# Column attention in 128x32 products, with the fifth block's diagonal spread by GpSimd and four chunks of the next x loaded early

**Profile.** How to read it: one execution, slowest core, us unless ns; L and a number is a source line. 1 busy time by engine, 2 the same in 40 slices (tenths; PEclk the granted TensorE clock), 3 DMA queues, 4 the chain that set the end, 5 groups by cost and what they waited for, 6 DMA issues and landing times.

```text
span 4380.0 us, 148075 instructions
## 1 busy us (share of the span) xinstructions
PE 3821.9 (87%) x59712; PEld 2801.0 (64%) x59712; DVE 2626.8 (60%) x4845; ACT 1714.2 (39%) x3365; POOL 549.5 (13%) x344
## 2 busy tenths in 40 slices
PE   6999899899988888889888888798887989877778
PEld 3687479459757774577745777457774677755555
DVE  4276248427625885258852688426883278767877
ACT  3244234324423553234532444324442244434444
POOL 0041023004101220022200222002210022100000
PEclk9999999999999999999999999999999999987997
DMA  7214322621434777347772577725776167699999
GB/s 242 79 50 134 112 82 62 204 71 52 151 104 145 229 228 252 91 145 229 228 261 66 166 232 231 237 63 186 230 229 231 37 213 229 211 325 338 372 359 323
DMA packets 571282, 813.14 MB, mean 186 GB/s; under 512 B 67873, under 2 KB 406785, under 8 KB 570625
## 3 DMA queue, kind: packets, MB, share of 16 engines
q1 hardware_dynamic: 356864, 515.44, 37.2%
q10 hardware_dynamic: 213760, 288.39, 18.8%
HBM read 499.65 MB, written 288.36 MB: 180 GB/s over the span
## 4 chain that ended last, share of the span: by engine, by line
PE 45%; DVE 21%; issue 15%; DMA 7%; ACT 7%; DVEq 1%; ACTq 1%; POOL 0%; SPq 0%; POOLq 0%
PE lo L443 11%; PE hi L443 8%; DVE zbuf L714 7%; PE hi L410 6%; ACT rbuf L862 6%; DVE pdiag L690 6%; PE lo L473 5%; DMA xa<-x 4%; PE hi L414 4%; PE hi L577 3%; PE hi L496 3%; PE hi L500 3%; DMA out<-t_main 3%; DVE t_main L761 2%; DVE nmax L680 2%
## 5 line engine op out<-in xcount | busy, mean ns | idle before, releaser
L847 ACT ACTIVATE prob<-lo,nmax 128x160 f32<-128x160 f32 x1600 | 530.1, 401 | 741.7 <-DVE nmax L680 741.7
L363 POOL TENSOR_TENSOR qdiag<-q_img,signed_quarter 128x640 f32<-128x640 f32 x320 | 533.4, 1668 | 1409.4 <-PE lo L473 1409.3
L523 PE MATMUL hi<-zc,wout 97*128 97x320 f32 x1600 | 552.4, 448 | 150.0 <-DVE zbuf L714 145.5
L443 PE MATMUL lo<-v_img,wconv 32*32 32x320 f32 (+8 forms) x16128 | 498.1, 519 | 121.3 <-issue 71.0
L473 PE MATMUL lo<-k_img,qdiag 128*128 128x160 f32 x3200 | 529.3, 314 | 34.5 <-POOL qdiag L363 32.1
L443 PEld LDWEIGHTS lo<-v_img,wconv 32*32 32x32 f32 x16128 | 329.0, 106 | 285.6 <-issue 223.2
L473 PEld LDWEIGHTS lo<-k_img,qdiag 128*128 128x128 f32 x3200 | 463.2, 197 | 59.1 <-issue 38.7
L720 DVE SCALAR_TENSOR_TENSOR zbuf<-rbuf,unleak,zbuf 128x1280 f32<-128x1280 f32 x200 | 310.3, 1552 | 267.8 <-ACT rbuf L862 267.8
L410 PE MATMUL hi<-xa,wqkv 128*32 128x400 f32 x4096 | 400.2, 523 | 80.2 <-DMA xa<-x 34.3
L523 PEld LDWEIGHTS hi<-zc,wout 97*128 97x128 f32 x1600 | 262.3, 191 | 283.8 <-DVE zbuf L714 245.5
L496 PEld LDWEIGHTS hi<-t_rest,pdiag 128*128 128x128 f32 x3200 | 402.2, 194 | 55.4 <-issue 24.5
(11 more groups left out here) (69 smaller groups left out, 4022.4 us busy)
## 6 DMA issues: line engine op xcount, KB each, us to landing
xa<-x SPq DMA_DIRECT2D x256, 800.0 KB, 7.2
xbuf<-x SPq DMA_DIRECT2D x200, 640.0 KB, 5.1
out<-zbuf ACTq DMA_DIRECT2D x200, 640.0 KB, 4.5
attended<-obuf ACTq DMA_DIRECT2D x960, 80.0 KB
t_main<-x SPq DMA_DIRECT2D x120, 640.0 KB, 9.7
out<-t_main ACTq DMA_DIRECT2D x120, 640.0 KB, 7.7
zt<-attended SPq DMA_DIRECT2D x200, 240.0 KB, 4.5
q_img<-attended SPq DMA_DIRECT2D x120, 240.0 KB, 10.2
```

Of the source, the lines that this page charges most:

```text
L363: pool.tensor_tensor(qdiag[:, m].rearrange("c q (g p) -> c q g p", g=G), q_img[:, u, :].rearrange("c (p q) -> c q p", q=NQ).unsqueeze(2).t ...
L443: mm = pe.matmul(banks[IC * o:IC * o + IC, g, 0:rows * cols].rearrange("p (r w) -> p r w", r=rows)[:, r0:r1, c0:c1], wconv[IC * g:IC * g + ...
L523: pe.matmul(pr_ps[PR_AT[n][f]][:, 0:2 * W], wout[:, 128 * f:128 * f + 128], zc[:, m, 2 * W * n:2 * W * n + 2 * W], start=True, stop=True). ...
L847: act.activation(prob[:, m, q].rearrange("p (n c) -> p n c", n=NQ), s_ps[n][:, H * a:H * a + H].rearrange("p (c n) -> p n c", n=NQ), ACT.E ...
```

**Timings so far.**

| what | value |
|---|---|
| median of three runs | 4383.99 us (4373.0 to 4395.94) |
| profiled execution, its own time | 4381.82 us |
| profiled execution, span | 4380.0 us |
| TensorE busy | 3821.9 us, 87% |
| VectorE busy | 2626.8 us, 60% |
| ScalarE busy | 1714.2 us, 39% |
| GpSimd busy | 549.5 us, 13% |
| mean granted TensorE clock | 0.958 |

**Task.**

```python
q = prelu(bn(conv1x1(feature, q_w), ...), q_alpha)     # k and val alike
qr = q.transpose(0, 3, 2, 1).reshape(B * W, H, IC)
kr = k.transpose(0, 3, 1, 2).reshape(B * W, IC, H)
att = jax.nn.softmax(jnp.matmul(qr, kr), axis=-1)
for w, ..., d in ((d1_w, ..., 1), (d2_w, ..., 3), (d3_w, ..., 5)):
    t = jax.nn.relu(bn(dconv(val, w, d), g, b, m, var))
    t = t.transpose(0, 3, 1, 2).reshape(B * W, H, IC)
    branches.append(jnp.matmul(att, t))
res = jnp.concatenate(branches, axis=0).reshape(B, W, H, 3 * IC)
res = res.transpose(0, 3, 2, 1)
out = prelu(bn(conv1x1(res, o_w), ...) + feature, o_alpha)
```

**Patch.** The four transposes of 32x160 into the diagonal blocks of `pdiag` become one of 128x160 into the new buffer `pcol`; GpSimd multiplies `pcol` by a 0/1 mask (`quarter`) and so spreads it over the diagonal of `pdiag`. TensorE's product with `t_rest`, one of 128x128 per block, becomes four of 128x32. `pdiag` is no longer cleared. Chunks 1 to 4 of the next image's x go into the first 33 columns of each quarter of `t_main`, once the attention has used them, instead of into the ring; the column of ones in `t_main` is written again for each image.

```diff
+EARLY_X = 4
+XT_COLS = 33
 def xa_slot(s):
-    return (s + NXA - 1) % NXA
+    return NXA - 1 if s == 0 else NXA + s - 1 if s <= EARLY_X else (s - EARLY_X - 1) % NXA
...
+            def early_rows(b, after, s):
+                sp.wait_ge(pv_done, after * NCH + (XT_COLS + 2))
+                load_rows(b, s)
...
-                for s in range(1, NS):
-                    if s >= NXA:
-                        sp.wait_ge(qkv_done, b * NJ + (3 * (s - NXA + 1) + 1))
+                for s in range(EARLY_X + 1, NS):
+                    if s >= EARLY_X + NXA:
+                        sp.wait_ge(qkv_done, b * NJ + (3 * (xa_freed_by(s) + 1) + 1))
                     load_rows(b, s)
...
                 for v in range(NCH):
                     load_for_proj(k, v, v % 2)
+                    if prefetch and v >= NCH - EARLY_X - 1 and v < NCH - 1:
+                        early_rows(b + 1, b, v - (NCH - EARLY_X - 1) + 1)
             load_rows(0, 0)
+            sp.wait_ge(setup_dve, SETUP_STEPS)
+            for s in range(1, EARLY_X + 1):
+                load_rows(0, s)
             with sp.Fori(0, LEAD) as b:
...
                 first_rows(b + 1, b + 1)
+                for s in range(1, EARLY_X + 1):
+                    early_rows(b + 1, b, s)
...
+            def spread_rest(U, m):
+                pool.wait_ge(pcol_done, U + 2)
+                pool.wait_ge(pv_done, U + 1)
+                pool.tensor_tensor(
+                    pdiag[:, m].rearrange("c q (g p) -> c q g p", g=G),
+                    pcol[:, m].unsqueeze(2).to_broadcast([128, NQ, G, IC]),
+                    quarter[:, :].unsqueeze(1).unsqueeze(3).to_broadcast([128, NQ, G, IC]),
+                    ALU.mult).then_inc(pdiag_done, 1)
...
-                pool.memset(pdiag[:, :, :, :], 0.0).then_inc(pdiag_clear, 1)
+                pool.memset(t_main[:, :, NB:NV], 1.0).then_inc(t_ones, 1)
                 stage_q(b, 0, 0)
                 for u in range(WG):
                     if u + 1 < WG:
                         stage_q(b, u + 1, (u + 1) % 2)
+                    spread_rest(b * NCH + u, u % 2)
...
                 for q in range(NQ):
-                    pe.matmul(pv_ps[:, NV * q:NV * q + NV], pdiag[:, m, q, :], t_rest[:, u, :],
-                              start=(q == 0), stop=False)
+                    for g in range(G):
+                        pe.matmul(pv_ps[IC * g:IC * g + IC, NV * q:NV * q + NV], pdiag[:, m, q, IC * g:IC * g + IC],
+                                  t_rest[:, u, :], start=(q == 0), stop=False)
...
-                dve.wait_ge(pv_done, U + 1)
-                for g in range(G):
-                    part = slice(IC * g, IC * g + IC)
-                    turned = dve.transpose(pdiag[part, m, :, part], prob[part, m, :, 128:H])
-                turned.then_inc(pdiag_done, 1)
+                dve.wait_ge(pdiag_done, U + 1)
+                dve.transpose(pcol[:, m], prob[:, m, :, 128:H]).then_inc(pcol_done, 1)
```

More of the change, by code:

```diff
@@ L60, in kept_after, with xa_freed_by @@
     return 5 * (j // 3) + KEPT_OF[j % 3]
+EARLY_X = 4
+XT_COLS = 33
 def xa_slot(s):
-    return (s + NXA - 1) % NXA
+    return NXA - 1 if s == 0 else NXA + s - 1 if s <= EARLY_X else (s - EARLY_X - 1) % NXA
+def xa_freed_by(s):
+    return max(i for i in range(s) if xa_slot(i) == xa_slot(s))
 def xa_loads(m):
@@ L107, in build @@
         ident = sb("ident", [128, 128])
+        quarter = sb("quarter", [128, G])
         signed_quarter = sb("signed_quarter", [128, G])
@@ L125, in build @@
         sb("x_region", [128, NXA * KT * BLK * RA * W])
+        xt = [t_main[:, WG * g:WG * g + XT_COLS, :].rearrange("p w d -> p (w d)")[:, 0:KT * BLK * RA * W].rearrange(
+            "p (t n h) -> p t n h", t=KT, n=BLK) for g in range(G)]
+        xa_bufs = [xa[:, m] for m in range(NXA)] + xt
         ZT = 2 * R * NB
@@ L134, in build @@
             probT = sb("probT", [128, 2, FIRST + 1, 128], columns_stage)
+            pcol = sb("pcol", [128, 2, NQ, IC], columns_stage)
             pdiag = sb("pdiag", [128, 2, NQ, 128], columns_stage)
@@ L177, in build @@
         waited = sem("waited")
-        xa_in = [sem(f"xa_in{m}") for m in range(NXA)]
+        xa_in = [sem(f"xa_in{m}") for m in range(NXA + EARLY_X)]
         qkv_done = sem("qkv_done")
@@ L194, in build @@
         pt_kept = sem("pt_kept")
-        pdiag_clear = sem("pdiag_clear")
+        pcol_done = sem("pcol_done")
         pdiag_done = sem("pdiag_done")
@@ L204, in build @@
         z_ones = sem("z_ones")
+        t_ones = sem("t_ones")
         z_turned = sem("z_turned")
@@ L222, in build @@
         last_z_out = [sem(f"last_z_out{m}") for m in range(RING)]
-        CONSTS = 3 + G
-        SETUP_STEPS = 15 + KT + 5 + ND + 2 + 2
+        CONSTS = 4 + 2 * G
+        SETUP_STEPS = 15 + KT + 5 + ND + 2 + 1
         ATT_DMAS = 3
         CREDIT = {rest_in: 16, qkv_done: 1, kept: 1, conv_kept_act: 1, conv_kept_dve: 1,
-                  s_done: 4, exp_done: NQ, pa_kept: 1, pt_kept: 1, pdiag_done: 1, pv_done: 2, o_kept: 1,
+                  s_done: 4, exp_done: NQ, pa_kept: 1, pt_kept: 1, pdiag_done: 2, pcol_done: 1, pv_done: 2, o_kept: 1,
                   z_added: 4, z_done: 1, pr_done: 1, zt_turned: 2, zc_kept: 2,
@@ L248, in load_rows @@
                 for t in range(KT):
-                    sp.dma_start(xa[:, xa_slot(s), t], x_blocks[b, :, t, :, RA * W * s:RA * W * (s + 1)]).then_inc(xa_in[xa_slot(s)], 16)
+                    sp.dma_start(xa_bufs[xa_slot(s)][:, t], x_blocks[b, :, t, :, RA * W * s:RA * W * (s + 1)]).then_inc(xa_in[xa_slot(s)], 16)
             def first_rows(b, after):
@@ L294, in attended_stored, with columns_stage_loads @@
                 sp.sem_inc(waited, 1)
-            def columns_stage_loads(b, k):
+            def columns_stage_loads(b, k, prefetch=True):
                 sp.wait_ge(conv_done, (b + 1) * NCONV)
@@ L319, in _ @@
             rest_moves(B - 1)
-            columns_stage_loads(B - 1, B - LEAD - 1)
+            columns_stage_loads(B - 1, B - LEAD - 1, prefetch=False)
             attended_stored(B)
@@ L350, in const @@
                 pool.wait_ge(consts, done[0])
-            for t in (ident[:, :], signed_quarter[:, :]):
+            for t in (ident[:, :], quarter[:, :], signed_quarter[:, :]):
                 const(pool.memset(t, 0.0))
@@ L355, in _ @@
                                      base=0, pattern=[[-1, 128]], channel_multiplier=1))
-            for g in range(G):
-                const(pool.memset(signed_quarter[IC * g:IC * g + IC, g:g + 1], 1.0))
+            for t in (quarter, signed_quarter):
+                for g in range(G):
+                    const(pool.memset(t[IC * g:IC * g + IC, g:g + 1], 1.0))
             assert done[0] == CONSTS
@@ L378, in columns @@
                     pool.wait_ge(z_ones, k + 1)
-                pool.sem_inc(waited, 1)
-                pool.memset(pdiag[:, :, :, :], 0.0).then_inc(pdiag_clear, 1)
+                    pool.sem_inc(waited, 1)
+                pool.memset(t_main[:, :, NB:NV], 1.0).then_inc(t_ones, 1)
                 stage_q(b, 0, 0)
@@ L406, in qkv @@
                     for t in range(KT):
-                        rows = xa[:, m, t].rearrange("p n (r w) -> p n r w", r=RA)
+                        rows = xa_bufs[m][:, t].rearrange("p n (r w) -> p n r w", r=RA)
                         for g in range(G):
@@ L489, in attend @@
                 U = b * NCH + u
-                pe.wait_ge(pdiag_done, U + 2)
+                pe.wait_ge(pdiag_done, U + 3)
                 pe.wait_ge(pa_kept, U + 2)
@@ L544, in columns @@
                     if u == 1:
+                        pe.wait_ge(t_ones, b + 1)
                         pe.wait_ge(rest_in, (b + 1) * (16 * G * G) + 16)
@@ L623, in _ @@
             step(dve.tensor_copy(wout[NB:NB + 1, :], pbias[NB:NB + 1, 3 * IC + NB:NPR]))
-            step(dve.memset(t_main[:, :, NB:NV], 1.0))
             step(dve.memset(t_rest[:, :, NB:NV], 1.0))
@@ L724, in columns @@
                 row_max(b * NCH, 0)
-                dve.wait_ge(pdiag_clear, b + 1)
                 for u in range(WG):
```

**After the run.** The edit cost 1.0% of the run time.

The changed kernel takes 4434.97 us, median of four runs (4417.33 to 4439.79); the kernel before took 4384.92 us beside it (4373.0 to 4395.94). The ratio is 1.0105, with a 95% interval of 1.0073 to 1.0137: slower by about 50 us.

The account below looks back on a forecast made before the run. The prediction took a loop through GpSimd's order to set the columns stages' units, early and late. From 4384 us, terms of +204, -90 and -40 gave 4458 us, range 4385 to 4525, with chance 0.82 of slower.

Parts of the forecast that it names:

- the loop in the early images: Columns stage, first three images: a loop through GpSimd's order takes 5.85 us, 1.7 over today's; 120 units, +204 us.
- The strongest way to the other side: GpSimd's new product far shorter than the staging: early loop +80, late units -206, x never waits -63; near 4195 us.
- the row: Profile row of an early columns-stage unit: GpSimd's existing product takes 1.60 us, assumed for the second product too.
- The late units: Columns stage, last five images: the loop takes about 7.5 us, some 0.45 less than now; 200 units, -90 us.
- The early loads of x: Rows stage: they attack 62.7 us of TensorE's waits for x; DMA sharing with last projected units leaves -40 us.

**Why the prediction was right, and which of its terms were not.**

The sign and the sum were right: 4458 us forecast, 4434.97 measured, +74 against +50. But of the three terms two were mis-sized and one had the wrong sign. That they nearly cancelled, and the sum came within 23 us, was luck; the reason for the sign, the loop in the early images, was not.

**The main cause is an order.** In the changed kernel GpSimd issues the new spread of `pcol` for unit u before the staging of q for unit u+2. The spread needs the transpose of u, VectorE puts that behind the row maxima of u+1, and those need the scores of u+1; so the scores of u+2 end up waiting for the scores of u+1, with two GpSimd products in between. In the first three images, which only attend, a unit grew from 4.17 to 5.43 us, and TensorE waited 200 us for the staging in the whole kernel, 171 of them within the columns stages of these images, where it had waited 32. With the two GpSimd products exchanged in order, and nothing else, the kernel took 4248.63 us, 0.9743 of the kernel before (0.9655 to 0.9831), and such a unit 3.91 us. That shows the cause. The prediction had this loop and its units right.

**Its size was off.** The prediction took the spread at 1.60 us, like the staging of the same shape, and got a loop of 5.85 us, +204 us. The spread took 1.25 us and the loop 5.43. Without the early loads, which also act in this stage, the three stages of early images grew by 660.4 - 517.3 = 143 us. The strongest way to the other side that the prediction named, a much shorter product on the contiguous transpose, came true in part, but the loop cost 143 us and not the 80 given there. The Trainium skill (GPSIMD Engine Reference, section 3.1 Elementwise) has 4497 ns for an addition of two float32 inputs of 2048 elements, which scaled to 640 elements makes 1.41 us as an estimate; the traces have 1.25 us for the spread and 1.58 to 1.69 us for the staging, one on each side. So the figure would have served the sum better than the row, but neither tells the two layouts apart.

**The late units gained more than forecast, and through another chain.** In the last five images, which also project, the prediction let the GpSimd loop set a unit at 7.5 us, -90 us. With a spread of 1.25 us the loop no longer held the scores up: TensorE waited for the staging 0.7 us in a whole late stage, and exchanging the two GpSimd products took only 11.9 us from all five. The chain of VectorE, TensorE and ScalarE through the residual (the addition of x to the projection) kept the pace, at 7.17 us in the trace. Without the early loads the five late stages fell from 1624.0 to 1485.6 us, -138 us. Before, VectorE worked so between the two residual additions:

```profile
2728.42 0.81 DVE L714 TENSOR_TENSOR zbuf<-hi,xbuf 128x640 f32<-128x640 f32 x1
...
2729.15 1.38 DVE L690 STREAM_TRANSPOSE pdiag<-prob 32x160 f32<-32x160 f32 x4
...
2730.88 0.82 DVE L714 TENSOR_TENSOR zbuf<-hi,xbuf 128x640 f32<-128x640 f32 x1
```

Three of the four transposes went from there (1.38 us to 0.33). The additions started 2.46 us apart and now start 1.72 us apart (2744.53 to 2746.25), where the second addition waits for the projection's second product, so about 0.7 of the 1.05 us came through. With the products with `t_rest` put back to 128x128 alone a late unit took 7.23 us: little of the gain is theirs. That the transposes bring the rest is read from the chain and was not tried alone. That one transpose over 128 partitions takes no longer than one over 32 (0.33 us each) agrees with the Trainium skill (VectorE: DVE Perf Modes, section The three transpose paths), by which the partitions are turned in independent 32x32 blocks.

**The early loads of x had the wrong sign.** This step failed: that of the 62.7 us of waits for x only some 23 are given back by sharing the DMA engines, which leaves -40 us. The waits did go, to 5.2 us, and all that lies outside the columns stages gained 41.5 us, 33.3 of them in the rows stages. But 6.4 MB per image now move in the last units of the stage before, beside the stores and loads of the running units; from 850 to 867 us, at the end of an early stage, the DMA engines are busy for 0.9 or more of the time. The sharing cost the columns stages 98 us and not 23, and the prediction had it for projecting units alone; it put the units of the early images at nothing. The early ones lost 45.4 us; VectorE waited there for the stores of attended columns (57.1 us in 12 waits of up to 5.2 us, against 1.5 us without the loads; its waits for the scores fell by 11.7 us beside it). The late ones lost 52.4 us, as the loads for the projection landed after 11.8 and 14.6 us instead of 5.6 and 4.6. With only the early loads taken out the kernel took 4388.42 us, 1.0003 of the kernel before (0.998 to 1.0026): in the medians they cost 47 us, by the two profiled executions 56.

So three terms of +204, -90 and -40 us were in fact about +143, -138 and, by the medians, +47 us. The loop ate the whole gain of the late units, and the early loads are what is left. Seen from the changed kernel, the loop's order is the largest single cost: turning it is worth 186 us by the medians, 171 us by the columns stages of the two profiled executions. The order turned and the early loads left out together were not tried.

**What to carry to other kernels.**

When work moves to an idle engine, write down its program order beside that of the engines it serves: an engine that is 21% busy can still set the pace if a late-needed product stands ahead of an early-needed one. Issue what the next unit needs at its start ahead of what this unit needs at its end. And a prefetch is worth its wait only if the DMA engines are free where it goes: count the bytes that the running units move in that stretch, not the average over the span.

**What the runs showed of the hardware.**

Two GpSimd products of the same shape (128x640 from float32, one operand a mask broadcast over 32) took different times: 1.25 us (1.252 to 1.258 in all 320) where the other operand is read in order from `pcol`, and 1.58 to 1.69 us where it is read from `q_img` with a step of five elements. A step in the read is the visible difference, but it was not varied alone.

VectorE's product with two operands in SBUF (L758) was not slowed in the changed kernel, where GpSimd is busy for 919 us instead of 550: it took 1552 ns on average before and after. The Trainium skill (SBUF — State Buffer, section Who interferes with whom) has such an instruction and a GpSimd one that reads SBUF exclude each other. In the changed kernel they barely met: a staging ran from 2746.89 to 2748.55 us, the VectorE product started at 2748.48. The trace of the kernel before has them meet for longer, the VectorE product first:

```profile
3522.58 1.55 DVE L720 SCALAR_TENSOR_TENSOR zbuf<-rbuf,unleak,zbuf 128x1280 f32<-128x1280 f32 x1 [1.34 <-ACT rbuf L862]
3523.53 2.06 POOL L363 TENSOR_TENSOR qdiag<-q_img,signed_quarter 128x640 f32<-128x640 f32 x1 [5.00 <-PE lo L473]
```

Its stagings in the late images took 1.57 to 1.62 us where they met no such product (22 of them), 1.71 to 1.74 us where they overlapped one by 0.26 to 0.27 us (175), and 2.06 us in the one that overlapped it by 0.59 us; the VectorE product kept its 1.55 us throughout. That agrees with the skill, as far as the GpSimd instruction is the one that gives way here. It is not all that lengthens a staging: in the changed kernel the late ones took 1.58 to 1.69 us, also those that met no product.
